# Cross attention over eight batches: Wout's banks, the inverse root of the first batches, and the order of copies, waits and q matmuls

**Profile.** The page is one execution under the profiler, slowest core; times in us unless marked ns, Lnnn a source line. Parts: engine busy times, 40 slices in busy tenths (PEclk is TensorE's granted clock), DMA queues, the critical chain, the costliest instruction groups (busy, mean ns, idle before and its releaser), DMA issues.

```text
span 595.9 us, 12087 instructions
## 1 busy us (share of the span) xinstructions
PE 555.3 (93%) x4529; PEld 369.0 (62%) x4529; DVE 375.7 (63%) x771; ACT 429.7 (72%) x1319; POOL 187.1 (31%) x234
## 2 busy tenths in 40 slices
PE   2898699999999999999999999999999999998897
PEld 2787477655875577655775577645875577644443
DVE  6898668668565767468465767468465762278211
ACT  2468867698668976698667976698767976599750
POOL 2745530590036400590036500581026500030000
PEclk9998689999999999999999999999999999999899
DMA  8958982299226952299226962299335942031102
GB/s 316 323 146 240 277 139 64 54 199 250 73 72 127 229 143 69 54 217 237 68 73 125 229 144 74 42 170 263 89 81 113 206 108 87 23 89 55 56 2 106
DMA packets 122730, 80.90 MB, mean 136 GB/s; under 512 B 102000, under 2 KB 103760, under 8 KB 122672
## 3 DMA queue, kind: packets, MB, share of 16 engines
q1 hardware_dynamic: 119408, 74.03, 53.2%
q0 software_dynamic: 3264, 6.10, 5.9%
HBM read 34.61 MB, written 8.39 MB: 72 GB/s over the span
## 4 chain that ended last, share of the span: by engine, by line
PE 77%; DVE 8%; SPq 5%; ACT 4%; issue 3%; DMA 2%; DVEq 0%
PE mm L507 24%; PE mm L553 19%; PE pv L617 11%; PE score L605 10%; PE score L581 8%; ACT score L726 3%; SPq L244 2%; DVE nmax L901 2%; SPq L229 2%; PE mm L532 2%; PE score L532 2%; DMA q_stack<-qT 1%; DVE o_buf L945 1%; PE pv L472 1%; DMA x_nat<-in_x 1%
## 5 line engine op out<-in xcount | busy, mean ns | idle before, releaser
L726 ACT ACTIVATE score<-score,nmax 128x256 f32<-128x256 f32 x512 | 230.1, 462 | 33.5 <-DVE nmax L901 32.7
L901 DVE TENSOR_REDUCE nmax<-score 128x2 f32<-128x512 f32 x256 | 164.2, 685 | 56.1 <-PE score L581 55.6
L507 PE MATMUL mm<-zT,wqT 128*128 128x256 f16 x1536 | 186.3, 276 | 0.0
L748 ACT ACTIVATE probs<-score 128x1024 f32<-128x1024 f32 x128 | 124.1, 1022 | 75.9 <-PE score L605 75.9
L553 PE MATMUL mm<-woT,aT 128*128 128x512 f16 x672 | 162.6, 379 | 4.1 <-DVE o_buf L945 4.1
L507 PEld LDWEIGHTS mm<-zT,wqT 128*128 128x128 f16 x1536 | 151.1, 99 | 22.1 <-issue 2.9
L726 ACT ACTIVATION_READ_ACCUMULATOR score<-score,nmax 128x1 f32 x512 | 112.5, 220 | 0.0
L553 PEld LDWEIGHTS mm<-woT,aT 128*128 128x128 f16 x672 | 65.3, 97 | 64.9 <-DVE o_buf L945 7.1
L581 PE MATMUL score<-k_stack,q_stack 97*128 97x256 f16 x512 | 78.9, 277 | 11.2 <-ACT score L726 7.4
L938 DVE TENSOR_TENSOR aT<-pv,aT 128x256 f16<-128x256 f32 x64 | 27.0, 424 | 93.0 <-ACT aT L756 92.0
L371 POOL CAST z_nat<-x_nat 128x1024 f16<-128x1024 f32 x12 | 12.4, 1037 | 216.2 <-DVE x_nat L892 216.2
(11 more groups left out here) (92 smaller groups left out, 378.0 us busy)
## 6 DMA issues: line engine op xcount, KB each, us to landing
ctx_sb<-in_ctx SPq DMA_DIRECT2D x8, 1024.0 KB, 6.3
res<-in_x SPq DMA_DIRECT2D x32, 256.0 KB, 3.4
out<-o_buf SPq DMA_DIRECT2D x32, 256.0 KB, 2.8
x_nat<-in_x SPq DMA_DIRECT2D x6, 1024.0 KB, 6.0
q_stack<-qT SPq DMA_DIRECT2D x84, 64.0 KB, 2.0
q_stack<-qT POOLq DMA_DIRECT2D x84, 64.0 KB, 8.2
woT<-in_L_xattn_Wq SPq DMA_DIRECT2D x8, 512.0 KB, 12.6
probs<-in_L_xattn_Wout SPq DMA_DIRECT2D x8, 512.0 KB, 4.7
```

Source lines behind the costliest of these rows:

```text
L507: last = pe.matmul(mm[i % 2][:, m2 * S:(m2 + 1) * S], wqT[:, wp, k, m * P:(m + 1) * P], zT[:, zp, k, :], start=(v2 == 0), stop=(v2 == KT * ...
L726: last = act.activation(score[n % 2][:, j, :], score[n % 2][:, j, :], ACT.Exp, bias=nmax[:, st, h, j, gl:gl + 1], accum_out=sums[:, st, h, ...
L748: act.activation(probs[:, g % 2, tt], score[n % 2][:], ACT.Exp).then_inc(exp_done, 1)
L901: dve.tensor_reduce(nmax[:, st, h, at, gl], score[n % 2][:, at, :], AX.X, ALU.max, negate=True).then_inc(max_done, 1)
```

**Old kernel.**

| what | value |
|---|---|
| median of three runs | 595.63 us |
| the profiled execution's own time | 597.72 us |
| its span, first to last instruction | 595.9 us |
| TensorE matmul busy | 555.3 us (93%) |
| ScalarE busy | 429.7 us (72%) |
| VectorE busy | 375.7 us (63%) |
| POOL busy | 187.1 us (31%) |
| the chain that ended last | PE 77%, DVE 8%, SP's queue 5%, ACT 4%, issue 3%, DMA 2% |

**Computes.**

```
z      = (x - mean) * rsqrt(var + 1e-5) * gamma + beta       per row
Q      = split_heads(z @ Wq.T);  K = V = split_heads(ctx)
probs  = softmax(Q K^T * 32**-0.5, masked keys -inf)
out    = x + merge_heads(probs @ V) @ Wout.T
```

**Patch.** In the first batches:

- VectorE makes the statistics and the variance (`row_var`); ScalarE makes the seed of the inverse root as exp(-ln(var)/2) (`rstd_seed`), and VectorE runs one Newton round in place of the integer seed and three rounds (batches 0 and 1 only).
- Batch 0's second 128 rows are centred by VectorE itself, no longer by ScalarE and POOL. The transposes of Wq and z0 alternate in pairs; only fills 0 to 7 of Wq precede q tile 0, and fills 8 to 15 follow it. The loads of gamma, beta and the mask, and of the context, change places with those of Wq.
- Wout keeps both `pv` banks all through (each fill waits for the split two fills before it); the log-sum rows of the first half go to `mm[1]`, and q tile 1 of batch 1 waits for them (`l_done`).
- Tile 1's copies are shared by SP and POOL. SP's copies of a tile move ahead of loads: tile 0 before Wout tile 0, tile 2 before the context, tile 3 before Wout tile 6 and x of batch 2. `turn_z(1)` moves ahead of Wout tile 5. POOL's `z_split` of batch 1 waits until both halves are normalised.
- The q matmuls of batch 1 start in step 10 instead of 11, 14 to a step.

In batches 1 to 6: the q matmuls in steps 13, 14 and 15 number 4, 18 and 16 (before 0, 14 and 14), and the first residual is added in step 5 instead of 6.

```diff
         def wq_bank(f):
-            if f < 14:
-                return score[f % 4 // 2][:, f % 2 * 2:f % 2 * 2 + 2]
+            if 12 <= f < 14:
+                return pv[f % 2][:]
+            return score[f % 4 // 2][:, f % 2 * 2:f % 2 * 2 + 2] if f < 12 else score[0][:, f % 2 * 2:f % 2 * 2 + 2]
+
+        def wo_bank(f):
             return pv[f % 2][:]
...
+        def l_bank(b, h):
+            return mm[1][0:J * HALF, 0:S] if known(b, 0) and h == 0 else pv[h][0:J * HALF, 0, :]
...
+            fill_q0_tile(0, (0, 1))
             load_wo(0)
-            fill_q0_tile(0, (0, 1))
             load_wo(1)
             turn_k(0, 0, 2)
-            fill_q0_tile(1, range(J))
+            fill_q0_tile(1, (0, 1))
             load_wo(2)
             turn_k(0, 0, 3)
             load_wo(3)
+            fill_q0_tile(2, (0, 1))
             load_c(1, 1)
-            fill_q0_tile(2, (0, 1))
             load_wo(4)
+            turn_z(1)
             load_wo(5)
-            turn_z(1)
+            fill_q0_tile(3, (0, 1))
             load_wo(6)
             sp.wait_ge(z0_ready, FILLS)
             load_x(2)
-            fill_q0_tile(3, (0, 1))
             load_wo(7)
...
             def z_split(a, st):
-                pool.wait_ge(norm_done, a * ST + st + 1)
+                pool.wait_ge(norm_done, a * ST + (ST if known(a, 1) else st + 1))
...
-            times_gamma(0)
             for c in range(4):
                 k_split(0, 0, c)
             fill_q0_tile(0, (2, 3))
-            times_gamma(1)
+            times_gamma()
+            fill_q0_tile(1, (2, 3))
...
                 if f < 2:
-                    pe.wait_ge(wq_lo, 15 + f)
-                elif f < 10 or f > 13:
+                    pe.wait_ge(wq_lo, 13 + f)
+                else:
                     pe.wait_ge(wo_lo, f - 1)
-                elif f < 13:
-                    pe.wait_ge(wo_lo, f)
-                else:
-                    pe.wait_ge(l_done, L_STEPS)
...
                     elif v == 0 and not known(a, 0):
                         pe.wait_ge(q_lo, i + 3)
+                        if i == 1:
+                            pe.wait_ge(l_done, L_STEPS)
...
-            Q_AT_STEP = [0] * 14 + [0, 14, 28]
+            Q_AT_STEP = [0] * 14 + [4, 22, 38]
...
-            Q_AT_STEP_FIRST = [0] * 11 + [15 * n for n in range(6)]
-            Q_AT_FIRST = [87 + 12 * g for g in range(G)] + [182, Q_ALL]
+            Q_AT_STEP_FIRST = [0] * 10 + [14 * n for n in range(7)]
+            Q_AT_FIRST = [92 + 12 * g for g in range(G)] + [182, Q_ALL]
...
+            def rstd_seed(a):
+                act.wait_ge(rstd_step, rstd_at(a) + 1)
+                act.activation(newton[:], var_eps[:], ACT.Ln).then_inc(seed_step, 1)
+                act.wait_ge(seed_step, 2 * a + 1)
+                act.activation(rstd[:], newton[:], ACT.Exp, scale=-0.5).then_inc(seed_step, 1)
...
-            O_ADDS, O_ADDS_LAST = (6, 8, 11, 14), (5, 9, 13)
+            O_ADDS, O_ADDS_LAST = (5, 8, 11, 14), (5, 9, 13)
```

More of the change, by code:

```diff
@@ L44 @@
 RSTD_STEPS = 3 + 4 * NEWTON
+RSTD_STEPS_ACT = 1 + 4
 L_STEPS = 5
@@ L586, in l_transposes @@
                 pe.wait_ge(lse_step, b * 6 + 3 * h + 3)
-                if known(b, 0):
-                    pe.wait_ge(wo_lo, WO_PV0.index(13) * 2 - 1 if h == 0 else W_FILLS)
+                if known(b, 0) and h == 0:
+                    pe.wait_ge(q_lo, FILLS)
+                elif known(b, 0):
+                    pe.wait_ge(wo_lo, W_FILLS)
                 else:
@@ L665, in _ @@
             mask_transpose()
[L666 to L667 removed]
             for i in range(2):
[L669 to L674 removed]
+                wq_transposes(2 * i)
+                wq_transposes(2 * i + 1)
+                z0_transposes(2 * i)
+                z0_transposes(2 * i + 1)
+            for f in range(4, 8):
                 wq_transposes(f)
             q_matmuls(0, 0, Q_MM, None)
[L677 removed]
+            for f in range(8, W_FILLS):
                 wq_transposes(f)
@@ L784, in iteration @@
                 att_split(b, G - 1, first)
-            centre(0)
-            for f in range(4):
-                wq_split(f)
+            rstd_seed(0)
             for i in range(2):
-                z0_split(i)
-            for f in range(4, 6):
-                wq_split(f)
-            for i in range(2, FILLS):
-                z0_split(i)
-            for f in range(6, 10):
+                wq_split(2 * i)
+                wq_split(2 * i + 1)
+                z0_split(2 * i)
+                z0_split(2 * i + 1)
+            for f in range(4, 8):
                 wq_split(f)
             q_split(0, 0)
-            for f in range(10, W_FILLS):
+            rstd_seed(1)
+            for f in range(8, W_FILLS):
                 wq_split(f)
@@ L1006, in _ @@
                 dve.memset(k_extra[:, :, :, 1 + r], unit).then_inc(extra_done, 1)
+            row_stats(0, 0)
+            row_stats(0, 1)
+            row_var(0)
             dve.wait_ge(mask_in, DMA)
             dve.tensor_copy(mask_f32, mask_u8).then_inc(mask_f, 1)
-            row_stats(0, 0)
-            row_stats(0, 1)
             row_rstd(0)
+            centre(0, 0)
+            normalise(0, 0)
             dve.wait_ge(mask_t, 1)
             dve.tensor_scalar(k_extra[:, :, :, 0].rearrange("p b c -> p (b c)"), score[1][:, 2, 0:B * ST], -1.0, 3e38, ALU.add, ALU.mult).then_inc(mask_ok, 1)
-            centre(0, 0)
-            normalise(0, 0)
+            centre(0, 1)
             normalise(0, 1)
-            for f in range(4):
-                wq_split(f)
-            for i in range(FILLS):
-                z0_split(i)
-            for f in range(4, 10):
+            for i in range(2):
+                wq_split(2 * i)
+                wq_split(2 * i + 1)
+                z0_split(2 * i)
+                z0_split(2 * i + 1)
+            for f in range(4, 8):
                 wq_split(f)
@@ L1024, in _ @@
             row_stats(1, 1)
+            row_var(1)
             q_split(0, 0)
             row_rstd(1)
-            for f in range(10, W_FILLS):
+            for f in range(8, W_FILLS):
                 wq_split(f)
```

106 lines of the change are left out of this document (52 added, 54 removed).

**After the run.** Faster: a run takes 2.5% less time than it did.

The changed kernel took **581.24 us** (median of 4 runs, 579.06 to 584.64); the kernel before, run in the same comparison, 597.80 (4 runs, 595.22 to 602.88). The ratio is 0.9745 with an interval of 0.9703 to 0.9787, so it is faster by 15 us, with 12.7 to 17.8 as the interval (the two medians alone differ by 16.6). The forecast was 10 us. The profiled execution took 582.48 us (span 580.6, clock 0.994) against 597.72 (595.9, 0.983).

| stretch | before | after | gained |
|---|---|---|---|
| start to first scores | 36.66 | 36.71 | -0.05 |
| first scores to step 8 | 23.76 | 23.91 | -0.15 |
| step 8 to first probabilities | 29.11 | 23.31 | 5.80 |
| first probabilities to batch 1's context load | 27.05 | 26.48 | 0.57 |
| batches 1 to 5 (context load to context load) | 336.54 | 330.90 | 5.64 |

The account below looks back on a forecast made before the run. Bounds: VectorE to first scores, ScalarE and TensorE's waits to first probabilities, TensorE in batches 1 to 6. Savings 4.3 + 0.55 + 5.2 = 10.05 us from 597.72 give 587.7, or 585.6 beside the median; range 578.5 to 592.

Parts of the forecast that it names:

- the likeliest case: Whole kernel: the forecast itself, 585.6 us, with its own range 582 to 589.5; chance 0.55.
- part 1: Start to first scores: fewer small root operations and earlier normalised rows save 2.1 us, first scores at 34.6.
- part 2: Steps 0 to 15 of batch 0: earlier copies and fewer waits save 2.2 us more, first probabilities at 85.2.
- the mask's move: Start of the kernel: moving the mask's issue back gives x one slot of SP, some 0.5 us.
- signs of being wrong: First scores not before 36, `turn_z` over 10 us, clock 0.50 through steps 12 to 15, or new gap before all second halves.
- Part 3: Second half of batch 0: five q matmuls moved into earlier steps save 0.55 us.
- Part 4: Batches 1 to 6: earlier residual and q matmuls save 5.2 us, limited by log-sum rows; bounds 2 and 9.4.
- A: Rival: only the first batch gains, as log-sum rows end every later wish; 590.8 us, chance 0.14.
- B: Rival: only later batches gain, as tile 2's copies, Wout tile 5 and slow clock eat the rest; 589.4 us, chance 0.13.
- D: Rival: slower, `turn_z` holds SP in batch 0, deciding from some 11.5 us; 597.9 us, chance 0.06.
- E: Rival: each wait taken away is ended by another at the same time; 595.6 us, chance 0.02.
- C: Rival: everything gains, 7 + 0.55 + 8.5 us; 579.6 us, chance 0.10.

Follow-up runs that it names:

- experiment 7: Kernel before with only the first residual added after step 5 instead of step 6; 593.88 us, ratio 0.9954.
- experiment 4: Kernel before with only the later batches' schedule: q matmuls 4, 18, 16 in steps 13 to 15, first residual in step 5; 593.35 us, ratio 0.9930.
- experiment 11: Changed kernel with the mask loaded first and the first two batches' inverse root by VectorE's three Newton rounds as before; 584.22 us, ratio 0.9758.
- experiment 2: Changed kernel with POOL's copies of q tile 2 between batch 1's two z splits, not behind both; 586.29 us, ratio 0.9809.
- experiment 1: Changed kernel with the mask's load moved from behind gamma and beta to the head of SP's queue; 581.41 us, ratio 0.9746.
- experiment 5: Changed kernel with the later batches' q pieces and residual addition as before, so the first batch's change alone; 588.22 us, ratio 0.9871.
- experiment 9: Changed kernel with the first log-sum rows loaded between the third and fourth context transposes on SP's queue; 579.96 us, ratio 0.9696.
- experiment 8: Changed kernel with mask first, POOL's copies of tiles 2 and 3 earlier, Wout tiles 4 and 5 before z's transposes, context behind; 584.22 us, ratio 0.9808.
- experiment 12: Changed kernel with the mask loaded first and the first log-sum rows loaded earlier on SP's queue; 580.04 us, ratio 0.9723.

**Why the prediction was right, and where its sizes were off.**

**The direction was right, and both halves gained by the mechanisms named, as in the likeliest case**; the sum was too small by about 5 us, and 581.24 lies just below the 582 to 589.5 given for that case. In the shown profiles errors of opposite sign partly cancelled: part 1 came 2.1 us short, and part 2 3.4 over.

*Part 1 (2.1 us) failed in the profile shown, by one term, the mask's move.* The seed costs 0.2 + 0.2 and hand-overs, 0.5 where I took two of 0.3, and one `normalise` 1.28. I had costed the mask's move as a gain of 0.5 and never asked who waits for the mask: VectorE takes it ahead of the Newton round. Its load landed 8.65 us after issue, where it took 1.5 ahead of everything, and the first scores at 36.71 were one of my own signs of being wrong. In the six other executions with the same start the wait was 1.8 to 2.3 us instead of 4.14, and the first scores came at 34.70 to 35.22 against the 34.6 predicted. With the start of before they come at 36.66, 37.24 and 37.31 (the kernel before, experiments 7 and 4), so 1.4 to 2.6 are usual: the 2.1 holds there, though the mask's term had the wrong sign. In experiment 11's one execution the root is worth more than I gave it, 4.2, because it stands twice on VectorE. No run undoes the other edits of the start, or the sharing of tile 1's copies, by itself.

*Part 2 was right up to step 8 and too cautious behind it.* `normalise` ended 9.3 us after the first scores, as predicted, and took 1.27 without POOL's split beside it, as against 2.67, which fits the Trainium skill's page "SBUF — State Buffer", section "Who interferes with whom": a pass of VectorE with two inputs in SBUF shares a read port with GpSimd. As for the copies, step 8 came just past the bound of 60.4 rather than at 58.2 here, with the 2.1 us that the start was late, and at 57.9 to 59.2 where the start was not held so long. Step 12 was predicted for 70.5 and came at 70.85, the wait in step 13 was 1.1 (2 predicted). The mis-sized term is the stretch from step 8 to the probabilities: 27.0 predicted, 23.3 measured (12.3 and 10.2 up to step 12, 14.7 and 13.1 behind it). Undoing one thing at a time, the place of x and of Wout's tile 6 is worth 3.6, the earlier q products 1.6, the banks 1.1; only the first is well clear of the 23.1 to 24.7 that the same code takes. I had let Wout tile 5 arrive late for fill 10, and set 0.7 us for the slow clock. TensorE stood 4.3 us ahead of step 8, and the clock was granted at 0.57 on the mean from 60 to 68 us (0.50, the 1.2 GHz level, from 62 to 66) and full after that:

```profile
60.00:68.00 8.00, 7.01 (x36) 5.35 (x37) 5.79 (x11) 5.60 (x23) 6.01 (x10) 0.57 0.89 213
68.00:76.00 8.00, 6.89 (x64) 6.02 (x63) 6.68 (x16) 6.43 (x25) 0.46 (x1) 1.00 0.91 287
```

(Columns as in the earlier trace rows.) The prediction drew from the Trainium skill, "TensorE: Matmul & The Clock Gate", Part 1 (the reduced clock is the default and activity lifts it), that steps 10 and 11 would both be slow. Here step 10 was and step 11 was not; in experiment 2 both were.

*Part 3* was 0.57 (0.55 predicted); the 26.48 us stand also in the profiles of experiments 1, 5 and 9.

*Part 4 (5.2 us) was mis-sized:* 5.64 in batches 1 to 5 and about 1.7 in batch 6 (batches 6 and 7 take 141.0 in experiment 5 and 139.3 here), 7.3. The limit was the one named, the log-sum rows at the end of SP's list, and a second that I had not seen, POOL's copies for step 8. But I gave batches 3 and 5 nothing for good, from one execution. In the changed kernel batch 2 lost its whole gain (67.39 us), 0.83 at the rows and 0.85 at step 8, and batches 3 and 5 did not (65.76 and 65.53); in experiment 4 it was batch 5 (67.38). Which batch is held changes from run to run, and few lose everything. Without the limit a batch gains 1.73, where I had reckoned 1.56.

*The rest, 1.8 us, is hardly the change's.* In batch 7, whose lists are the same, the kernel before ran its products slowly around 556 us and the changed one did not, some 1.5 us in all. Such a slow stretch shows there in five of the fourteen profiles, of both kernels (before, experiments 7, 8, 9 and 11). The lines are

```profile
555.79 1.94 PE L617 MATMUL pv<-probs,ctx_sb 128*32 128x256 f32 x16
```

```profile
541.80 1.07 PE L626 MATMUL pv<-probs,ctx_sb 128*32 128x256 f32 x16
```

Of the rivals, A and B are out (experiments 4 and 5: both halves gain), and so are D (`turn_z` took 6.30, not 11.5) and E. C, everything gains, at 579.6, is nearer to the measured time than the forecast. Three small sums of the prediction don't come out as written (the rows normalised at 14.56, not 14.65; part 4's terms 5.1, not 5.2; D's 73.3 and five steps of 4.4 make 95.3, not 97.5); none moves the forecast by more than 0.1.

**What to carry to other kernels.**

When a small load moves back on a queue, list who waits for it before counting the slot it frees; here 2 KB behind two broadcast loads held the engine whose work had been shortened. A wait that the chain shows is worth its length only if nothing stands just behind it, and undoing the parts singly sets the load order (3.6 us) clear of the rest, while the banks and the q products come out at what one execution differs from the next: profile the same code more than once before dividing a few microseconds. Where a stage ends on the last entry of a queue, compare when the data were ready with when the queue came to them: the log-sum rows lay 5 us there, and moving one entry took away the waits for them.

**What the runs showed of the hardware that was not expected.**

- A load of 2 KB took 1.5 to 1.7 us to land at the head of the queue, 8.65 behind two loads of 0.5 MB into all partitions, and 6.6 in another execution of the same start; the two broadcast loads ahead of it took 8.1 and 8.9, and 6.1 and 6.9.
- POOL's six small copies, on a queue of their own, took 6.83 us to land just behind 2 MB of loads from SP, and 5.47 behind 1.5 MB.
- Ln and Exp of 128x2 took 0.20 us each on ScalarE, as much as one small operation of VectorE.
- How long the slow clock lasts differs between executions of the same code: the 14 q products of step 10 took 2.33 us in experiments 1, 9 and 11, 2.52 in the changed kernel, 3.13 in experiment 5 and 3.17 in experiment 12; at the full clock they take 1.69. They took 3.17 too where step 8 came earlier (54.55 and 53.42, experiments 2 and 8), which is within that spread.
